# Second attention: h moved by 64 bytes in SBUF, from 256 to 192 bytes modulo 512 before its weights

## The chip, the cores and the metric

One NeuronCore of a Trainium2 chip runs the program. The metric is the device time of one execution in microseconds; the figure for a kernel is the median of its runs. The profile is of one more execution, taken by the hardware profiler.

## What is computed

Two transformer blocks in a row over 128 sequences of 64 tokens with 256 features (8192 tokens), all in float32.

```python
# block 0: attention with 16 heads of 16, then an MLP of width 1024, both gated by a condition
x = x + gate_msa * attention0(modulate(layernorm(x)))
x = x + gate_mlp * (gelu(modulate(layernorm(x)) @ fc1.T + b) @ fc2.T + b)
# block 1: the attention that the change touches, 16 heads of 64
h = ln(x, ln1_g, ln1_b) + shift
q, k, v = (h @ Wqkv.T).split(3)              # 256 -> 3 x 1024
q, k = ln(q, qn_g, qn_b), ln(k, kn_g, kn_b)  # over each head's 64
x = x + softmax(q @ k.T / 8) @ v @ Wout.T
# then 8 experts that each choose 1024 tokens: gate, top-k, MLP of width 1024, added back
```

## The kernel before

The 8192 tokens are 64 tiles of 128 tokens (two sequences a tile) that stay in SBUF. The stages follow each other: the first attention, the first MLP (16 groups of 4 tiles), the second attention (64 tiles), routing, and the experts. Each engine has its own program, with the loops over tiles written as a software pipeline, and semaphores between them.

A float32 product is made of three matmuls: both operands are split into a high part of type float32r and the rest (`_hi`, `_lo`), and `split_product` (lines 128 to 130) issues low by high, high by low, high by high into the same PSUM bank; `split_sum` (lines 136 to 138) does the same for sums that share a bank. For each matmul TensorE first loads one operand of 128 columns, the stationary one, and then streams the other, the moving one. The profile shows the load as PEld and the stream as PE, both on the line of the matmul.

In the second attention, for tile i, TensorE does, in this order:

1. the query-key product: 4 blocks of 512 columns, each of 2 halves of the 256 features and 3 matmuls (24 matmuls of 128x512). `a1_h_hi` or `a1_h_lo` is stationary, `wqk1_hi` or `wqk1_lo` is moving. Behind the second block stand two transposes of the tile of two turns ago (`a1_xs`, line 1444);
2. the first half of the V product (6 matmuls of 128x512 with h stationary; the moving weights lie in `w_parts`), 8 transposes of the softmax `a1_p` of the tile before (line 1496), the second half of V (6 more);
3. attention times V for the tile before: 64 matmuls of 64x64 with `a1_PT` and `a1_vs` (line 1512);
4. 16 transposes of the normalised q and k `a1_qk` (line 1453), 4 small matmuls with the expert gate (`a1_xsT`, `wgate`);
5. the output projection of the tile before: 24 matmuls of 128x256, `a1_o_hi` or `a1_o_lo` stationary, the output weights in `w_parts` moving; inside it two transposes for the next tile's h (line 1460) and the 64 matmuls of 64x64 of this tile's scores (line 1436, `a1_qT` and `a1_kT`).

VectorE normalises, subtracts the maximum, splits h and o and so on; ScalarE squares, takes exponentials and copies out of PSUM; GpSimd takes the inverse roots.

SBUF tensors are laid out by `Mem.sb` in the order of the calls, one behind another in each partition, each start rounded up to 32 bytes. Tensors whose names end in `_apart` are read by nothing; they only push what follows them. Sizes in bytes a partition, in order, from the weights to h: `w_parts` 32768, two tables of 1024, `wqk1_hi` and `wqk1_lo` 16384 each, `wgate` 64, `qn`, `kn` 32 each, `a1_xhat` 1024, four small tensors of 32 each, `a1_hT` 1024, then `a1_h_hi` and `a1_h_lo` of 1024 each, `a1_sq` 8192, three of 128, `a1_qk` 8192. Behind these the first MLP and the second attention lay their own tensors in the same space: the MLP first `m0_apart`, `m0_b2` 1024, `m0_xhat` and `m0_hT` 4096 each, `m0_h_hi` and `m0_h_lo` 4096 each, `m0_u`, `m0_u_hi` and `m0_u_lo` 8192 each; the attention `a1_qT` and `a1_kT` 4096 each, `a1_vs` 8192, `a1_p` 4096, `a1_mx`, `a1_sm`, `a1_rs` 64 each, `a1_PT` 4096, `a1_o_hi` and `a1_o_lo` 4096 each, `a1_xs` and `a1_xsT` 1024 each, `a1_wout` 8192. In front of `w_parts` lie `pair_hi` and `pair_lo` 4096 each (the MLP's h of every other group), `tokens_apart` 192 and the tokens 65536.

Of the kernel before, what the change touches and what calls it, by code (L numbers as in the profile page):

```python
# [10 lines left out]
F32R = mybir.dt.float32r  # L11
# [5 lines left out]
P = 128  # L17
# [4 lines left out]
H = 16  # L22
# [3 lines left out]
V1 = H * HD1  # L26
# [114 lines left out]
class Mem:  # L141


    def __init__(self, nc, ctx):
        self.nc, self.ctx, self.sems = nc, ctx, []
# [42 lines left out]
class AttentionStart:  # L188
# [7 lines left out]
    def __init__(self, m):  # L196
        self.xhat = m.sb("a1_xhat", [P, D])
        self.st = m.sb("a1_st", [P, 6])
        self.mv = m.sb("a1_mv", [P, 2])
        self.veps = m.sb("a1_veps", [P, 1])  # L200
        self.rstd = m.sb("a1_rstd", [P, 1])
        self.hT = m.sb("a1_hT", [P, DC, P])
        self.h_hi, self.h_lo = m.sb("a1_h_hi", [P, DC, P], F32R), m.sb("a1_h_lo", [P, DC, P], F32R)
        self.sq = m.sb("a1_sq", [P, QK1])
        self.ss, self.vq, self.rq = (m.sb("a1_" + n, [P, 2 * H]) for n in ("ss", "vq", "rq"))
        self.qk = m.sb("a1_qk", [P, QK1])
        self.wv = self.sq[:, :].rearrange("p (c n) -> p c n", c=DC)
        self.gates = self.qk[:, 0:GT * D].rearrange("p (k d) -> p k d", k=GT)
        self.gated = [self.gates[:, 2 * n:2 * n + 2, :] for n in range(2)]
        self.tmps = [self.qk[:, (GT + 2 * n) * D:(GT + 2 * n + 2) * D].rearrange("p (k d) -> p k d", k=2) for n in range(2)]  # L210
        self.s = {n: m.sem("a1_" + n) for n in self.NAMES}


def attention0_phase(nc, a, g):

    with ExitStack() as ctx:
# [13 lines left out]
        rs = m.sb("a0_rs", [P, H])  # L230
        PT = late[:, 0:H * P].rearrange("p (n j q) -> p n j q", n=2, j=H // 2)
        o_sb = m.sb("a0_o", [P, D])
# [115 lines left out]
        def scalar(act):  # L348
            def step(i, has, turn):
                def turned_out(n):  # L350
                    act.wait_ge(s["pT"], 2 * (i - 4) + n + 1)
                    nc.scalar.copy(PT[:, turn % 2, 4 * n:4 * n + 4, :].rearrange("p j q -> p (j q)"),
                                   b_pt[:, :]).then_inc(s["pT_out"], 1)
# [326 lines left out]
        def tensor(pe):  # L680
# [12 lines left out]
            def step(i, has, turn):  # L693
# [34 lines left out]
                if has(-5):  # L728
# [5 lines left out]
                    for j in range(H // 2):  # L734
                        for b in range(2):
                            toks = slice(b * S, (b + 1) * S)
                            last = nc.tensor.matmul(b_o[toks, 2 * j * HV:2 * (j + 1) * HV],
                                                    PT[:, (turn - 5) % 2, j, toks],
                                                    g.vm[:, (turn - 5) % VB, b, j, :], start=True, stop=True)
# [94 lines left out]
def mlp0_phase(nc, a, g):  # L834

    with ExitStack() as ctx:
        m = Mem(nc, ctx)
        start = g.mlp
        b1, st, mv, veps, rstd = start.b1, start.st, start.mv, start.veps, start.rstd
        m.sb("m0_apart", [P, 48])  # L840
        b2 = m.sb("m0_b2", [P, D])
        xhat = m.sb("m0_xhat", [P, GT, D])
        hT = m.sb("m0_hT", [P, DC, GTOK])
# [318 lines left out]
def attention1_phase(nc, a, out, g):  # L1162

    with ExitStack() as ctx:
        m = Mem(nc, ctx)
# [4 lines left out]
        qT, kT = m.sb("a1_qT", [P, H // 2, P]), m.sb("a1_kT", [P, H // 2, P])  # L1170
        vs = m.sb("a1_vs", [P, 2, 2, V1 // 2])
        pr = m.sb("a1_p", [P, H, S])
        mx = m.sb("a1_mx", [P, H])
        sm = m.sb("a1_sm", [P, H])
        rs = m.sb("a1_rs", [P, H])
        PT = m.sb("a1_PT", [P, H // 2, P])
        o_hi, o_lo = (m.sb("a1_o_" + n, [P, V1], F32R) for n in ("hi", "lo"))
        xs = m.sb("a1_xs", [P, D])
        xsT = m.sb("a1_xsT", [P, DC, P])
        wout = m.sb("a1_wout", [P, H // 2, D])  # L1180
# [25 lines left out]
        def scalar(act):  # L1206
            def step(i, has, turn):
# [33 lines left out]
                if has(-1):  # L1241
                    for n in range(2):
                        act.wait_ge(s[f"pT{n}"], i)
                        nc.scalar.copy(PT[:, 4 * n:4 * n + 4, :].rearrange("p j q -> p (j q)"), b_b[n][:, :])\
                            .then_inc(s["pT_out"], 1)
# [176 lines left out]
        def tensor(pe):  # L1422
            def step(i, has, turn):
# [76 lines left out]
                if has(-1):  # L1500
# [4 lines left out]
                    for mm in range(4):  # L1505
                        for b in range(2):
                            toks = slice(b * S, (b + 1) * S)
                            for c in range(2):
                                for r in range(2):
# [3 lines left out]
                                        b_b[r][c * HD1:(c + 1) * HD1, mm * P + b * S:mm * P + (b + 1) * S],  # L1513
                                        vs[keys, (turn - 1) % 2, b, j * HD1:(j + 1) * HD1], PT[keys, j, toks],
                                        start=True, stop=True)
# [665 lines left out]
def program(nc, a, out, phases=9):  # L2181
    with ExitStack() as ctx:
# [12 lines left out]
        with ExitStack() as ctx0:  # L2195
# [29 lines left out]
            g.qn, g.kn = (m0.sb(n, [P, 2])[:, :] for n in ("qn", "kn"))  # L2225
            g.att = AttentionStart(m0)
            mlp = mlp0_phase(nc, a, g)
            second = attention1_phase(nc, a, out, g)
            with nc.Block() as block:
                @block.sync  # L2230
# [157 lines left out]
```

## Time and profile before

| | |
|---|---|
| timed runs | 2416.98, 2419.65, 2421.07 us; median 2419.65 |
| the profiled execution | span 2416.7 us from its first to its last instruction; no other time of it is listed |
| TensorE busy | 2303.5 us of the span (95%), 24912 matmuls |
| weight loads busy | 2044.4 us (85%) |
| VectorE, ScalarE, GpSimd busy | 1986.6, 1475.3, 1036.8 us |
| granted TensorE clock, mean | 0.969 of full speed |
| second attention on TensorE | from 814.1 to 1933.1 us |

A busy TensorE in this table is a matmul in flight, and matmuls are pipelined: a matmul of 128x512 is shown with about 0.39 us although the next one begins 0.23 us after it. What such a matmul costs the engine is the distance between the starts of two that follow each other. "Idle" is time of an engine before an instruction, with what released it.

### The profile page before, as it was taken

What the parts mean: (1) busy time and instruction counts of PE and PEld (TensorE: products, weight loads), DVE (VectorE), ACT (ScalarE), POOL (GpSimd) and SP (SyncE); (2) the same over time, 40 slices, a digit from 0 to 9 for tenths busy, and PEclk for the clock granted to TensorE, in tenths of its full rate; (3) what the DMA queues carried; (4) which work ended last, traced back from release to release, by engine and by line L of the source; (5) the groups of instructions that cost most, each with busy time, mean ns of one, the idle gap of its engine ahead of it and who ended that gap; (6) DMA issues with size and microseconds to landing.
All of it is one profiled execution on the core that took longest, in us unless ns stands there. A gap on an engine that the chain in (4) does not pass through costs nothing. (4 is left out here: it accounts for less than half of the span.)

```text
span 2416.7 us, 67172 instructions
## 1 busy us (share of the span) xinstructions
PE 2303.5 (95%) x24912; PEld 2044.4 (85%) x24912; DVE 1986.6 (82%) x3838; ACT 1475.3 (61%) x2919; POOL 1036.8 (43%) x941
## 2 busy tenths in 40 slices
PE   7999999999999899999999999999999828999997
PEld 6888888899999788888888888888888717999996
DVE  8999999767676799999999999999999778666663
ACT  6999998766666455555555555555555454556553
POOL 5888888300000234343434344444434204545544
PEclk9999999999999999999999999999999856999999
DMA  4111110111011000000000000000000022334423
GB/s 146 43 40 42 40 43 24 48 34 33 22 33 33 27 15 18 13 17 13 17 17 13 17 13 17 13 17 13 17 13 17 18 58 71 95 93 86 99 51 35
DMA packets 78721, 89.21 MB, mean 37 GB/s; under 512 B 18481, under 2 KB 72497, under 8 KB 76081
## 3 DMA queue, kind: packets, MB, share of 16 engines
q1 hardware_dynamic: 66352, 71.10, 9.5%
q0 software_dynamic: 12288, 17.05, 4.3%
q8 instruction: 50, 0.82, 0.1%
q14 instruction: 31, 0.25, 0.0%
HBM read 62.42 MB, written 25.69 MB: 36 GB/s over the span
## 5 line engine op out<-in xcount | busy, mean ns | idle before, releaser
L1287 POOL TENSOR_TENSOR a_rq<-a_vq,minus_half 128x8 f32<-128x8 f32 x256 | 417.9, 1642 | 97.3 <-DVE a_vq L1311 97.3
L1230 ACT ACTIVATE a_sq<-a_bqk 128x512 f32<-128x512 f32 x256 | 152.6, 597 | 404.6 <-PE a_bqk L130 402.1
L1282 POOL TENSOR_TENSOR a_rstd<-a_veps,minus_half 128x1 f32<-128x1 f32 x63 | 34.8, 552 | 564.3 <-DVE a_veps L1358 564.3
L128 PE MATMUL a_bqk<-wqk_hi,a_h_lo 128*128 128x512 f32 x512 | 207.5, 405 | 3.3 <-DVE a_h_lo L1327 3.3
L130 PE MATMUL a_bqk<-wqk_hi,a_h_hi 128*128 128x512 f32 x512 | 201.0, 393 | 0.0
L129 PE MATMUL a_bqk<-wqk_lo,a_h_hi 128*128 128x512 f32 x512 | 200.9, 392 | 0.0
L1303 DVE TENSOR_TENSOR a_qk<-a_bqk,a_rq 128x512 f32<-128x512 f32 x256 | 175.7, 687 | 30.0 <-POOL a_rq L1287 29.9
L2093 DVE TENSOR_TENSOR e_u_lo<-e_u,e_u_hi 128x512 fp32r<-128x512 f32 x128 | 88.4, 691 | 120.2 <-ACT e_u_hi L1980 120.2
L1975 ACT ACTIVATE e_u<-e_bu,e_b 128x512 f32<-128x512 f32 x128 | 88.2, 689 | 148.1 <-PE e_bu L130 145.6
L1295 DVE TENSOR_REDUCE a_ss<-a_sq 128x8 f32<-128x512 f32 x256 | 173.8, 679 | 2.7 <-ACT a_sq L1230 1.0
L128 PE MATMUL a_bb<-w_parts,a_o_lo 128*128 128x256 f32 x512 | 161.2, 315 | 0.5 <-DVE a_o_lo L1401 0.5
L919 ACT ACTIVATE m_u<-m_bu,m_small 128x512 f32<-128x512 f32 x128 | 88.4, 691 | 118.0 <-PE m_bu L130 116.2
L1064 DVE TENSOR_TENSOR m_u_lo<-m_u,m_u_hi 128x512 fp32r<-128x512 f32 x128 | 88.2, 689 | 82.6 <-ACT m_u_hi L926 82.5
L1215 ACT COPY a_vs<-a_ba 64x512 f32<-64x512 f32 x256 | 148.8, 581 | 5.5 <-PE a_ba L130 0.9
L940 POOL TENSOR_TENSOR m_small<-m_small,minus_half 128x4 f32<-128x4 f32 x14 | 19.7, 1404 | 298.0 <-DVE m_small L958 298.0
L136 PE MATMUL m_by<-w_parts,m_u_lo 128*128 128x256 f32 x512 | 144.4, 282 | 0.0
L136 PE MATMUL e_by<-e_w_hi,e_u_lo 128*128 128x256 f32 x512 | 144.2, 282 | 0.0
L129 PE MATMUL a_bb<-w_parts,a_o_hi 128*128 128x256 f32 x512 | 144.1, 282 | 0.0
L130 PE MATMUL a_bb<-w_parts,a_o_hi 128*128 128x256 f32 x512 | 143.8, 281 | 0.0
L137 PE MATMUL m_by<-w_parts,m_u_hi 128*128 128x256 f32 x512 | 142.5, 278 | 0.0
L137 PE MATMUL e_by<-e_w_lo,e_u_hi 128*128 128x256 f32 x512 | 142.4, 278 | 0.0
L138 PE MATMUL m_by<-w_parts,m_u_hi 128*128 128x256 f32 x512 | 142.2, 278 | 0.0
(335 smaller groups left out, 8040.4 us busy)
## 6 DMA issues: line engine op xcount, KB each, us to landing
a_qk<-gates_of_rows SPq DMA_DIRECT2D x32, 256.0 KB, 4.3
tokens<-a_xs SPq DMA_DIRECT2D x64, 128.0 KB, 1.7
out<-a_xs SPq DMA_DIRECT2D x64, 128.0 KB, 1.7
e_w<-in_fc1s SPq DMA_DIRECT2D x8, 1024.0 KB, 5.0
e_w<-in_fc2s SPq DMA_DIRECT2D x8, 1024.0 KB, 4.8
a_gate<-gates_of_rows SPq DMA_DIRECT2D x122, 64.0 KB, 2.5
X<-in_x SPq DMA_DIRECT2D x56, 128.0 KB, 2.1
wst<-in_qkv_w SPq DMA_DIRECT2D x16, 128.0 KB, 2.5
```

The source lines that it names most:

```text
L128: tensor.matmul(to, w_lo, x_hi, start=start, stop=False)
L129: tensor.matmul(to, w_hi, x_lo, start=False, stop=False)
L130: return tensor.matmul(to, w_hi, x_hi, start=False, stop=stop)
L136: tensor.matmul(to, w_lo, x_hi, start=start, stop=False, skip_group_check=True)
L137: tensor.matmul(to, w_hi, x_lo, start=False, stop=False, skip_group_check=True)
L138: return tensor.matmul(to, w_hi, x_hi, start=False, stop=stop, skip_group_check=True)
L919: nc.scalar.activation(uf[:, n % RING, :], b_u[n % 2][:, :], ACT.Gelu_apprx_tanh, bias=b1[:, n:n + 1]).then_inc(s["gelu"], 1)
L1215: nc.scalar.copy(vs[n * S:(n + 1) * S, turn % 2, b, :], b_a[b * S:(b + 1) * S, n * BK:(n + 1) * BK]).then_inc(s["v_out"], 1)
L1230: nc.scalar.activation(sq[:, n * BK:(n + 1) * BK], b_qk[:, n * BK:(n + 1) * BK], ACT.Square).then_inc(s["sq"], 1)
L1287: nc.gpsimd.tensor_tensor(rq[:, 8 * n:8 * n + 8], vq[:, 8 * n:8 * n + 8], g.mhalf[:, 0:8], ALU.pow).then_inc(s["rq"], 1)
L1295: nc.vector.reduce_sum(ss[:, n * 8:(n + 1) * 8], sq[:, n * BK:(n + 1) * BK].rearrange("p (h d) -> p h d", d=HD1), AX)\
L1303: nc.vector.tensor_tensor(qk[:, n * BK:(n + 1) * BK].rearrange("p (h d) -> p h d", d=HD1), b_qk[:, n * BK:(n + 1) * BK].rearrange("p (h d) ...
```

## The change

An unused tensor of 64 bytes a partition is put in front of `a1_h_hi`, so that it and all behind it start 64 bytes later; `m0_apart` is 64 bytes shorter, so that the tensors of the first MLP stay where they are. In the second attention `a1_PT` goes in front of `a1_mx` and `a1_sm`, and `a1_rs` goes behind `a1_o_lo`, so that `a1_o_hi` and `a1_o_lo` start where they did. No instruction is added, removed or moved.

```diff
@@ AttentionStart
         self.hT = m.sb("a1_hT", [P, DC, P])
+        m.sb("a1_products_apart", [P, 16])
         self.h_hi, self.h_lo = m.sb("a1_h_hi", [P, DC, P], F32R), m.sb("a1_h_lo", [P, DC, P], F32R)
@@ mlp0_phase
-        m.sb("m0_apart", [P, 48])
+        m.sb("m0_apart", [P, 32])
         b2 = m.sb("m0_b2", [P, D])
@@ attention1_phase
         pr = m.sb("a1_p", [P, H, S])
+        PT = m.sb("a1_PT", [P, H // 2, P])
         mx = m.sb("a1_mx", [P, H])
         sm = m.sb("a1_sm", [P, H])
+        o_hi, o_lo = (m.sb("a1_o_" + n, [P, V1], F32R) for n in ("hi", "lo"))
         rs = m.sb("a1_rs", [P, H])
-        PT = m.sb("a1_PT", [P, H // 2, P])
-        o_hi, o_lo = (m.sb("a1_o_" + n, [P, V1], F32R) for n in ("hi", "lo"))
         xs = m.sb("a1_xs", [P, D])
```

## Rows read from the trace of the kernel before

**Rows 1.** The page: the span, and the busiest engine with its share.
```profile
span 2416.7 us, 67172 instructions
PE 2303.5 (95%) x24912; PEld 2044.4 (85%) x24912; DVE 1986.6 (82%) x3838; ACT 1475.3 (61%) x2919; POOL 1036.8 (43%) x941
```

**Rows 2.** Windows: busy time by engine in second attention's loop, first MLP.
```profile
865.00:1909.00 1044.00, 1044.00 (x13430) 913.67 (x13429) 947.79 (x1767) 557.20 (x978) 431.47 (x304) 1.00 0.05 15
447.00:810.00 363.00, 363.00 (x2395) 330.51 (x2393) 246.18 (x522) 239.68 (x496) 22.74 (x19) 1.00 0.11 32
```

**Rows 3.** Waits from 1000 to 1900 us: TensorE's only row.
```profile
PEld a_bb L1512 <- issue: 18.7, 53, 0.4
```

**Rows 4.** Timeline of PE, one tile, second attention: start us, us, instruction.
```profile
1503.93 0.40 PE L128 MATMUL a_bqk<-wqk_hi,a_h_lo 128*128 128x512 f32 x1
...
1505.09 0.39 PE L130 MATMUL a_bqk<-wqk_hi,a_h_hi 128*128 128x512 f32 x1
...
1506.45 0.39 PE L130 MATMUL a_bqk<-wqk_hi,a_h_hi 128*128 128x512 f32 x1
1506.68 0.38 PE L1444 MATMUL a_bb<-consts_sb,a_xs 128*128 128x128 f32 x2
...
1507.13 0.40 PE L129 MATMUL a_bqk<-wqk_lo,a_h_hi 128*128 128x512 f32 x1
...
1509.22 0.39 PE L129 MATMUL a_bqk<-wqk_lo,a_h_hi 128*128 128x512 f32 x1
...
1511.04 1.03 PE L1496 MATMUL a_bb<-consts_sb,a_p 128*128 128x128 f32 x8
...
1512.14 0.40 PE L129 MATMUL a_ba<-w_parts,a_h_hi 128*128 128x512 f32 x1
...
1513.06 0.39 PE L130 MATMUL a_ba<-w_parts,a_h_hi 128*128 128x512 f32 x1
...
1521.03 0.40 PE L128 MATMUL a_bqk<-wqk_hi,a_h_lo 128*128 128x512 f32 x1
```

**Rows 5.** Timeline of PE in the first MLP, 24 matmuls.
```profile
500.99 0.28 PE L136 MATMUL m_by<-w_parts,m_u_lo 128*128 128x256 f32 x1
...
501.59 0.28 PE L138 MATMUL m_by<-w_parts,m_u_hi 128*128 128x256 f32 x1
...
502.38 0.39 PE L128 MATMUL m_bu<-pair_hi,w_parts 128*128 128x512 f32 x1
...
503.75 0.28 PE L136 MATMUL m_by<-w_parts,m_u_lo 128*128 128x256 f32 x1
```

**Rows 6.** Timeline of PE: output projection of the second attention.
```profile
1501.35 0.28 PE L129 MATMUL a_bb<-w_parts,a_o_hi 128*128 128x256 f32 x1
...
1501.82 0.28 PE L130 MATMUL a_bb<-w_parts,a_o_hi 128*128 128x256 f32 x1
...
1503.34 0.28 PE L129 MATMUL a_bb<-w_parts,a_o_hi 128*128 128x256 f32 x1
...
1516.84 0.28 PE L129 MATMUL a_bb<-w_parts,a_o_hi 128*128 128x256 f32 x1
...
1517.20 0.28 PE L129 MATMUL a_bb<-w_parts,a_o_hi 128*128 128x256 f32 x1
...
1517.99 0.28 PE L130 MATMUL a_bb<-w_parts,a_o_hi 128*128 128x256 f32 x1
```

**Rows 7.** Groups of PE instructions: xcount | busy us, mean ns | idle before.
```profile
L1453 PE MATMUL a_bqk<-consts_sb,a_qk 128*128 128x128 f32 x1024 | 126.6, 276 | 2.9 <-DVE a_qk L1303 2.8
...
L1436 PE MATMUL a_ba<-a_kT,a_qT 64*64 64x64 f32 x4096 | 75.2, 223 | 1.2 <-DVE a_kT L1405 1.2
L1512 PE MATMUL a_bb<-a_PT,a_vs 64*64 64x64 f32 x4096 | 75.2, 223 | 0.8 <-ACT a_PT L1244 0.8
...
L1444 PE MATMUL a_bb<-consts_sb,a_xs 128*128 128x128 f32 x128 | 24.5, 272 | 2.6 <-DVE a_xs L1354 2.6
```

**Rows 8.** Timeline of DVE in the same tile.
```profile
1509.38 1.23 DVE L1372 TENSOR_TENSOR a_p<-a_p,a_rs 128x1024 f32<-128x1024 f32 x1
```

## The prediction

> **What bounds the kernel.** I read the page first: TensorE is busy for 2303.5 of 2416.7 us, every other engine less [rows 1]. Since the change touches one stage, I then read the windows of that stage. In 1044 us of the second attention's loop TensorE is busy for all of the 1044, at a granted clock of 1.00 (the 2.4 GHz level); VectorE, the next, for 947.8 [rows 2]. The list of waits agrees: over 900 us of the loop TensorE waits for no other engine, only 18.7 us for its own issue in front of the 64x64 matmuls [rows 3]. So the stage runs at the pace of TensorE's own stream: 1503.93 to 1521.03 is one tile, 17.10 us [rows 4], and 64 tiles take 1.1 ms. What a matmul costs is then not its shown 0.39 us but the distance to the start of the next one, read from the timeline.
>
> **What the change can touch.** Take the start of the moving weights as zero modulo 512: between `w_parts`, `wqk1_hi` and `wqk1_lo` lie only multiples of 512, so all have that residue. From `wqk1_lo` to `a1_h_hi` lie 64 + 2x32 + 4x32 = 256 bytes beside multiples of 512: h stands at 256, the weights 256 further. The 64 bytes added put it at 320, the weights 192 further. `a1_o_hi` stands at 256 + 3x128 + 3x64 = 832, that is 320, before, and at 320 + 384 + 2x64 = 832 after, the same. The MLP's h and u stand at 320 (832, by `m0_apart`) before and after. So 36 matmuls a tile (24 for query-key, 12 for V), 2304 in all, get another distance between the h that is loaded and the weights that stream meanwhile; and 320 is one that the trace shows already, in the output projection and in the MLP.
>
> **Cost before, step by step.** Start to start, the 36 matmuls of one shape go at more than one pace [rows 4]. From 1503.93, 5 take 1.16 us (232 ns each); from 1505.09, 6 take 1.36 (226.7 each), and the last before the transposes 230. From 1507.13, 9 take 2.09 (232.2 each), then 8 take 1.82 (227.5). From 1512.14, 4 take 0.92 (230). So each of the three stretches enters slow, for 5, 9 or 10 and 4 matmuls, and settles at 226.7 if it is long enough. Counted over 226.7, the stretches lose 27 + 3, 50 + 6 and 13 ns: 99 ns for 33 matmuls. For the three others (two behind transposes, one before the 64x64 matmuls) I take the same mean, 3 ns: 108 ns a tile, times 64 is 6.9 us. This is the most that a better distance gives if the settled pace stays.
>
> Does it stay? At 320, with 256 moving columns, the settled pace is 7 matmuls in 0.79 us, 113 ns, in the MLP (from 501.59) [rows 5] and in the output projection (from 1517.20) [rows 6]: for 512 columns 226, the same as the settled 226.7 at 256. The pace goes with the columns, not with the distance, and I keep it.
>
> **Cost after.** At 320 the entries are there too. The MLP's second product: 5 matmuls from 500.99 take 0.60 us, 120 each, 7 over 113: 35 ns an entry [rows 5]. The output projection: 3 from 1516.84 take 0.36, 21 ns an entry; its two shorter batches go at 117.5 (4 in 0.47 from 1501.35) and 118 (5 in 0.59 from 1503.34 to 1503.93) and end unsettled [rows 4, 6]. Each matmul has one load of 128 columns, whether 256 or 512 stream, so I price the entry by matmul and not by column: three entries at 21 to 35 ns are 63 to 105 ns, in the middle 84, against 99 now. That is 15 ns a tile, 1.0 us in all. The bounds are all entries gone, -6.9 us, and none of the 36 settled: at the slowest stretch seen, 5.5 ns over, 36 x 5.5 = 198, which is 90 more than 108, +5.8 us. At the 118 of the unsettled batches (4.7 over) it would be 169, +3.9 us. I take the middle entry, since both settling and entering are seen at 320 with the same roles (a loaded operand at 320, weights moving).
>
> One row speaks more directly on 512 columns, though with the roles exchanged (weights loaded, h at 320 moving): the MLP's first product, 6 in 1.37 us from 502.38, 228 to 229 each [rows 5]. Some 2 ns over 226.7 is 60 to 80 ns a tile, also close to the 108 of now.
>
> **The edits beside h.** All else behind h moves by 64 bytes, but `a1_PT` moves back by 128: from 192 past `a1_vs` to 0. Scores run at distance 0 already, since `a1_qT` and `a1_kT` lie 4096 apart: 4096 matmuls of the same form, 75.2 us, 223 ns, against 75.2 and 223 of attention times V at 192 [rows 7]. I count this at nothing; were it 1 ns each, 4 us. The transposed tiles `a1_qk` and `a1_xs` stand 192 from each other and show 276 and 272 ns [rows 7]; the difference comes with the waiting first ones, and I count the 64 bytes there, and at the small gate product, at nothing. Other engines' operands move by 64 bytes in 32-byte steps; they don't set the pace (VectorE has 96 us of room in 1044 [rows 2]). Even the largest gain, 0.11 us a tile, meets no wait: the nearest, the softmax, is ready at 1510.61 and used at 1511.04, 0.43 us later [rows 4, 8]; if that cover went, transposes would wait. No queue and no DMA changes.
>
> **Sum.** The profiled execution's span of 2416.7 us less 1.0 is 2415.7. The median of the runs is 2.95 above that span, so I say 2418.7. A measurement here tells about 0.2%, 4.8 us, from no change, which is 76 ns a tile.
>
> **Rivals.**
> (a) The distance has no part in it. The slow entries come from the way the loads fall into step behind transposes and shorter matmuls, and not from addresses. For it: entries occur at 256 and at 320 alike [rows 5, 6]. Against it: matmuls of one shape and one pair of tensors differ by 5 ns within a stretch without any wait. The time is then 2419.65.
> The Trainium skill (TensorE: Matmul & The Clock Gate, Step-by-step: what each phase is for) says that TensorE has two independent read ports, so that loading the next weights takes nothing from the running matmul; by it the change is worth nothing at all. The uneven paces above don't fit a stream that nothing disturbs, but no row yet ties them to an address.
> (b) At 320 the 512-column matmuls settle at once, because half of each stream has no load beside it. Then nearly all 108 ns go: 2412.8. It counts as faster only if 76 of the 108 go. Against it: five entries at 320, none without loss.
> (c) They never settle at 320: +5.8 us, 2425.5, slower. It decides from a mean of 5.1 ns over 226.7, (108 + 76) / 36. For it: two of three batches of the output projection end unsettled; against it: these are short, and lose 4.7.
> (d) The settled pace itself is a loss by the distance: a column each cycle at 2.4 GHz would be 213.3 for 512, so 36 x 16.4 ns, 38 us, 2382. Against it: the same pace per column at two distances.
> The same page (Back-to-back issue gap) gives N / 2.4 + 2.5 ns, 215.8 for 512 columns; by it the sum would be 32 us, an estimate. The settled rows show 226.7.
>
> **Chances.** Forecast (entries a little cheaper, or otherwise within 4.8 us) 0.36; (a) 0.22; (b) 0.22; (c) 0.17; (d) 0.03. So faster 0.25, same 0.58, slower 0.17. The range takes in (b) and (c), and 1.5 us of the runs' own spread at both ends: 2411 to 2427. It leaves out (d). The forecast's own range, by 63 and 169 ns a tile, is 2417.3 to 2423.6.
>
> **What would show it.** In the new timeline: starts of the 36 matmuls at 226.7 when settled, and how many at each of the three entries are over 230; the tile's period between 17.05 and 17.16 us; the projection's 113, and the 64x64 matmuls' 75.2 us, unchanged. A settled pace below 225, a period under 17.02 or over 17.18, or a row of waits of TensorE for another engine would make the prediction wrong.

## The result: slower, and the profile after

The changed kernel takes 2424.77 us (median of 7 runs) against 2418.86 of the kernel before (7 runs): ratio 1.0029, 95% interval 1.0019 to 1.0038. It is slower, by what rival (c) gave, "they never settle at 320", where I had said 2418.7 and no change that a measurement can tell. The profiled execution has a span of 2422.0 us and a time of 2423.85.

The page after, span and busy engines [answers rows 1], and the window of the second attention's loop with its columns as in [rows 2]:

```profile
span 2422.0 us, 67172 instructions
PE 2310.5 (95%) x24912; PEld 2044.1 (84%) x24912; DVE 1989.8 (82%) x3838; ACT 1476.0 (61%) x2919; POOL 1036.6 (43%) x941
```

```profile
865.00:1909.00 1044.00, 1044.00 (x13326) 907.32 (x13325) 945.43 (x1756) 552.49 (x969) 427.34 (x302) 1.00 0.05 15
```

TensorE is busy throughout as before, at the same granted clock of 1.00, and gets through 13326 matmuls in 1044 us where it got through 13430. It still waits for no other engine; its only row in the waits from 1000 to 1900 us is the old one [rows 3]:

```profile
PEld a_bb L1513 <- issue: 19.3, 53, 0.4
```

So the time went into the pace of TensorE's own stream. The timeline of PE over one tile after (start us, us, instruction), the answer to [rows 4]:

```profile
1506.37 0.28 PE L128 MATMUL a_bb<-w_parts,a_o_lo 128*128 128x256 f32 x1
...
1506.71 0.39 PE L128 MATMUL a_bqk<-wqk_hi,a_h_lo 128*128 128x512 f32 x1
1506.93 0.40 PE L129 MATMUL a_bqk<-wqk_lo,a_h_hi 128*128 128x512 f32 x1
...
1509.27 0.39 PE L130 MATMUL a_bqk<-wqk_hi,a_h_hi 128*128 128x512 f32 x1
...
1510.19 0.39 PE L130 MATMUL a_bqk<-wqk_hi,a_h_hi 128*128 128x512 f32 x1
...
1513.69 0.41 PE L130 MATMUL a_ba<-w_parts,a_h_hi 128*128 128x512 f32 x1
...
1515.04 0.39 PE L129 MATMUL a_ba<-w_parts,a_h_hi 128*128 128x512 f32 x1
...
1515.97 0.39 PE L130 MATMUL a_ba<-w_parts,a_h_hi 128*128 128x512 f32 x1
...
1523.92 0.39 PE L128 MATMUL a_bqk<-wqk_hi,a_h_lo 128*128 128x512 f32 x1
```

The tile takes 1506.71 to 1523.92, 17.21 us, against 17.10, to the nanosecond 113 ns more; times 64 that is 7.2 us. The medians differ by 5.91 us, and the interval allows 4.6 to 9.2, so the tiles account for the loss. From 1506.93, 10 matmuls take 2.34 us, 234 ns each; from 1510.19, 15 take 3.50, 233.3; from 1515.04, 4 take 0.93. These no longer settle at 226.7. The rows round to 10 ns; the trace's own starts show two beats (a beat is the time from one start to the next), 231 and 236 ns, that alternate through most of each stretch. The output projection, whose o did not move, reaches its settled pace: 3 matmuls from 1506.37 take 0.34, 113 ns.

The 64x64 matmuls of scores and of attention times V, the second now with both operands on one residue, cost what they did [rows 7]:

```profile
L1437 PE MATMUL a_ba<-a_kT,a_qT 64*64 64x64 f32 x4096 | 75.1, 223 | 1.2 <-DVE a_kT L1406 1.2
L1513 PE MATMUL a_bb<-a_PT,a_vs 64*64 64x64 f32 x4096 | 75.1, 223 | 0.8 <-ACT a_PT L1245 0.8
```

### The profile page after: what moved, and what is told of

It is laid out like the page before. It is cut to its first block and busy times, and to the rows that moved or that the text cites. A ratio compares the mean times of both kernels' runs of the same rounds, so it can differ in the third digit from the quotient of the medians.

```text
span 2422.0 us, 67172 instructions
## 1 busy us (share of the span) xinstructions
PE 2310.5 (95%) x24912; PEld 2044.1 (84%) x24912; DVE 1989.8 (82%) x3838; ACT 1476.0 (61%) x2919; POOL 1036.6 (43%) x941
```

## The experiments

Theory 1: the distance between the loaded h and the weights that stream decides the pace. Theory 2: one of the other tensors that moved does. Theory 3: it is the place of h itself. "Distance" below is the start of the loaded operand less the start of the streamed one; the weights of a product with h start at 0 modulo 512, so a place of h is also its distance. "The tile" is the median time between the starts of successive tiles, over 59 of them. Except for two timings each run is one execution. Whole times of single executions scatter by several us (h320 and h64 below have the same tile, and 2426.51 and 2432.14 us); the tile repeats within 2 ns, but for single early tiles, so it shows much smaller differences.

### h alone (h320)

A distance is set by moving small tensors of the other engines from in front of h to behind it or back, so that every other operand of TensorE stays; `a1_hT` and `a1_sq`, which TensorE doesn't read, go with h.

```diff
         self.st = m.sb("a1_st", [P, 6])
         self.mv = m.sb("a1_mv", [P, 2])
-        self.veps = m.sb("a1_veps", [P, 1])
-        self.rstd = m.sb("a1_rstd", [P, 1])
+        self.ss = m.sb("a1_ss", [P, 2 * H])
...
         self.sq = m.sb("a1_sq", [P, QK1])
-        self.ss, self.vq, self.rq = (m.sb("a1_" + n, [P, 2 * H]) for n in ("ss", "vq", "rq"))
+        self.veps = m.sb("a1_veps", [P, 1])
+        self.rstd = m.sb("a1_rstd", [P, 1])
+        self.vq = m.sb("a1_vq", [P, 2 * H])
+        self.rq = m.sb("a1_rq", [P, 2 * H])
```

> h alone at 320 (weights 192 further), every other operand of TensorE where it is before. Theory 1, the distance from h to the weights decides: the 36 matmuls alternate 236 and 231 ns as in the changed kernel, the tile takes 17.21 us. Theory 2, one of the other tensors that moved decides (PT on the residue of vs, the transposed tiles): 17.10 us, settled pace 226.7. Theory 3, it is h's own place and not the distance: 17.21 us too.

Measured: 2426.51 us against 2419.43, the tile 17.247 us. Its timeline of PE:

```profile
1508.16 0.40 PE L128 MATMUL a_bqk<-wqk_hi,a_h_lo 128*128 128x512 f32 x1
...
1511.66 0.39 PE L130 MATMUL a_bqk<-wqk_hi,a_h_hi 128*128 128x512 f32 x1
...
1515.16 0.39 PE L130 MATMUL a_ba<-w_parts,a_h_hi 128*128 128x512 f32 x1
...
1525.41 0.40 PE L128 MATMUL a_bqk<-wqk_hi,a_h_lo 128*128 128x512 f32 x1
```

15 matmuls take 3.50 us, 233.3 each, as in the changed kernel. h alone costs 147 ns a tile, more than the whole change (113).

### All but h (others)

```diff
 # against the changed kernel
-        m.sb("a1_products_apart", [P, 16])
         self.h_hi, self.h_lo = ...
+        m.sb("a1_products_apart", [P, 16])
```

> The changed kernel with the 64 bytes behind h instead of in front of it: h stays at 256, all other tensors are where the change put them. Theories 1 and 3: 17.10 us a tile. Theory 2: 17.21 us.

Measured: 2419.36 us, the tile 17.047 us, 53 ns under the kernel before.

```profile
1506.44 0.40 PE L128 MATMUL a_bqk<-wqk_hi,a_h_lo 128*128 128x512 f32 x1
...
1507.60 0.39 PE L130 MATMUL a_bqk<-wqk_hi,a_h_hi 128*128 128x512 f32 x1
...
1508.96 0.39 PE L130 MATMUL a_bqk<-wqk_hi,a_h_hi 128*128 128x512 f32 x1
...
1523.49 0.40 PE L128 MATMUL a_bqk<-wqk_hi,a_h_lo 128*128 128x512 f32 x1
```

From 1507.60, 6 matmuls take 1.36: h at 256 settles at 226.7 again. Theory 2 falls: the other moves gain, which no theory had said. With h's 147 they make 94 of the 113 ns. Summed start to start by product, h320 puts 151 ns on the 36 products with h and takes 4 off the output projection; `others` takes 16 off the 36 and 37 off the projection; the change puts 134 on the 36 and takes 20 off the projection. From `others` to the changed kernel the 36 thus take 150 ns more, as in h320, and the projection 17 more, although its operands lie where they did: its first batch runs at 115 ns from the second matmul on in `others`, and comes to 114 only at the fifth in the changed kernel. So nearly all of the other 19 ns lie there.

### The weights moved after h (wqk64)

```diff
 # against the changed kernel
+            m0.sb("wqk1_apart", [P, 16])
             g.wq_hi, g.wq_lo = ...
...
-        m.sb("a1_products_apart", [P, 16])
```

> The changed kernel with the 64 bytes in front of the query-key weights: h is at its new place, 256 from the query-key weights again and 320 from the V weights. Theory 1: the 24 query-key matmuls settle at 226.7 ns as before the change, the 12 of V alternate 231 and 236; a tile takes 17.13 to 17.17 us. Theory 3, h's own place: all 36 alternate, 17.21 us. Theory 2: 17.21 us, but with the query-key matmuls settled.

Measured: 2419.97 us, the tile 17.133 us.

```profile
1504.70 0.39 PE L128 MATMUL a_bqk<-wqk_hi,a_h_lo 128*128 128x512 f32 x1
...
1506.52 0.39 PE L130 MATMUL a_bqk<-wqk_hi,a_h_hi 128*128 128x512 f32 x1
...
1509.74 0.39 PE L128 MATMUL a_ba<-w_parts,a_h_lo 128*128 128x512 f32 x1
...
1511.14 1.03 PE L1496 MATMUL a_bb<-consts_sb,a_p 128*128 128x128 f32 x8
```

h lies where the change put it; of TensorE's other operands `wgate` and `a1_xhat` lie 64 bytes further. The products of h with the query-key weights, at a distance of 256 again, settle (8 from 1504.70 in 1.82 us by the rounded rows, 226.6 each by the trace's own starts); those with the V weights, at 320, don't (6 in 1.40, 233.3). Theory 3 falls, theory 1 stands: it is the distance of the pair. V goes steadily at 233 to 234 here and not in two beats, with the same mean.

### The distances one by one (h192, h384, h128, h64, h0, h288, h224)

The edit is that of h320, with other small tensors moved.

> h alone at 192, so that the streamed weights lie 320 further than what is loaded, as in the MLP's first product (weights loaded, its h streamed 320 further). Theory 1, if only the distance from the loaded to the streamed operand counts: the MLP's three paces 227, 229, 231 ns, 229.2 in the mean, 2.5 over 226.7, so 90 ns a tile against 108 before, 17.08 us. Theory 3 gives no number. If the distance has no part in it: 17.10 us.

> h alone at 384 (weights 128 further). Theory 1a, 256 is the best because it is the farthest from the same residue, and each step away costs: over 320's 17.247 us a tile. Theory 1b, each distance has a settled pattern of its own, good or bad, in no order: any from 17.0 to 17.3 us, 16 ns x 36 at most over the settled 226.7.

> h alone at 128 (weights 384 further). Theory 1a: slower than 192's 17.153 us, about as 384 if the two directions are alike. Theory 1b: a pattern of its own.

> h alone at 64 (weights 448 further). Theory 1a: slower still, 36 x 10 to 16 ns over the settled pace, 17.35 to 17.55 us. Theory 1b: a pattern of its own.

> h alone at 0, on the residue of its weights. Theory 1a: the slowest of all distances. Theory 1b: a pattern of its own; if the steps from 256 to 320 and 192 are the only ones that hurt, 17.0 to 17.1 us.

> h alone at 288, half a step between 256 (17.100 us, settles) and 320 (17.247, never settles). Theory 1c, that the distance counts modulo 256 in steps of 64: one of these two patterns, or a mean between them, 17.10 to 17.25 us. If the fine position counts too: a pattern not seen so far.

> h alone at 224, half a step between 192 (17.153 us) and 256 (17.100). Theory 1c: 17.10 to 17.15 us. If the fine position counts too: a pattern not seen so far, which at the best settles at once, 17.00 us.

| h at | run, us | the tile, us | pace of the 36 in ns, once it repeats |
|---|---|---|---|
| 256 (before) | 2418.03 to 2419.43, one run beside each group | 17.100 | 226.7 |
| 0 | 2418.28 | 17.100 | 226.7, the same entries |
| 320 | 2426.51 | 17.247 | 231, 236 by turns |
| 64 | 2432.14 | 17.247 | 231, 236 by turns |
| 384 | 2429.23 | 17.220 | seven beats from 228 to 241, mean 232.4 |
| 128 | 2430.27 | 17.220 | the same seven |
| 192 | 2420.84 | 17.153 | first stretch 233; then 226, 229, 232 by turns |
| 288 | 2426.96 | 17.260 | 233 to 234 in the first stretch, then 232, 235 |
| 224 | 2428.17 | 17.240 | 231, 235, 233, 234 by turns |

h192 from its second matmul on, then h0 in its first stretch:

```profile
1505.41 0.40 PE L129 MATMUL a_bqk<-wqk_lo,a_h_hi 128*128 128x512 f32 x1
...
1507.97 0.38 PE L1446 MATMUL a_bb<-consts_sb,a_xs 128*128 128x128 f32 x2
...
1509.35 0.39 PE L130 MATMUL a_bqk<-wqk_hi,a_h_hi 128*128 128x512 f32 x1
...
1512.10 0.39 PE L130 MATMUL a_ba<-w_parts,a_h_hi 128*128 128x512 f32 x1
```

```profile
1505.86 0.39 PE L130 MATMUL a_bqk<-wqk_hi,a_h_hi 128*128 128x512 f32 x1
...
1507.22 0.39 PE L130 MATMUL a_bqk<-wqk_hi,a_h_hi 128*128 128x512 f32 x1
```

The same 15 matmuls of query-key and V in h64 (as in h320 above), h128 and h384:

```profile
1517.13 0.39 PE L130 MATMUL a_bqk<-wqk_hi,a_h_hi 128*128 128x512 f32 x1
...
1520.62 0.39 PE L130 MATMUL a_ba<-w_parts,a_h_hi 128*128 128x512 f32 x1
```

```profile
1516.59 0.39 PE L130 MATMUL a_bqk<-wqk_hi,a_h_hi 128*128 128x512 f32 x1
...
1520.08 0.40 PE L130 MATMUL a_ba<-w_parts,a_h_hi 128*128 128x512 f32 x1
```

```profile
1513.96 0.39 PE L130 MATMUL a_bqk<-wqk_hi,a_h_hi 128*128 128x512 f32 x1
...
1517.44 0.40 PE L130 MATMUL a_ba<-w_parts,a_h_hi 128*128 128x512 f32 x1
```

Two distances that differ by 256 have the same tile and, within 1 or 2 ns, the same sequence of paces: 0 and 256, 64 and 320, 128 and 384. So what counts here is the distance modulo 256, and the change went from 0 to 64. Theory 1a falls with h0, which is not the slowest but shares the best tile with 256. Theory 1b holds: each distance has its own repeating pattern, and of the distances tried only 0 modulo 256 reaches 226.7. Theory 1c falls with h288 and h224: 32 bytes give patterns of their own, and both tiles are slower than those of the two neighbours.

h192 was half right: 12 matmuls from 1509.35 take 2.75 us, 229.2 each, the three paces of the MLP's first product [rows 5], as theory 1 says of the same distance (the MLP loads weights at 0 and streams h at 320, and 0 less 320 is 192 modulo 256); but the first stretch stays in a second pattern of that distance, 11 matmuls in 2.56 us, 233 each, which is some 46 of the 73 ns between 17.153 and 17.08. Its trace also has the other case, the third tile, then the end of the projection ahead of the tile shown above:

```profile
853.05 0.28 PE L128 MATMUL a_bb<-w_parts,a_o_lo 128*128 128x256 f32 x1
...
853.39 0.39 PE L128 MATMUL a_bqk<-wqk_hi,a_h_lo 128*128 128x512 f32 x1
...
855.91 0.40 PE L130 MATMUL a_bqk<-wqk_hi,a_h_hi 128*128 128x512 f32 x1
```

```profile
1504.70 0.28 PE L130 MATMUL a_bb<-w_parts,a_o_hi 128*128 128x256 f32 x1
...
1505.17 0.40 PE L128 MATMUL a_bqk<-wqk_hi,a_h_lo 128*128 128x512 f32 x1
```

In the third tile the projection ahead had settled (3 in 0.34, 113 each), the first stretch of h went at 229 (11 in 2.52), and the tile took 17.108; in the later one the projection ahead went at 118 (4 in 0.47). So at one distance either pattern can come, and here it went with the pace of what ran just before. That it is the cause was not tried by a run of its own.

The tile holds such effects on other products too. In h384, h128 and h288 the long batch of the output projection, with o and its weights unmoved, doesn't come down to 113:

```profile
1506.28 0.28 PE L129 MATMUL a_bb<-w_parts,a_o_hi 128*128 128x256 f32 x1
...
1507.46 0.28 PE L130 MATMUL a_bb<-w_parts,a_o_hi 128*128 128x256 f32 x1
```

These 10 of h384 take 1.18 us, 118 each; the projection makes 13 of the 120 ns by which that tile is over the kernel before, and the 36 products with h make 106.

### The distance of o, and the width (others_o256, after_256cols)

```diff
 # others_o256, against others
         PT = m.sb("a1_PT", [P, H // 2, P])
         mx = m.sb("a1_mx", [P, H])
-        sm = m.sb("a1_sm", [P, H])
         o_hi, o_lo = ...
+        sm = m.sb("a1_sm", [P, H])
 # after_256cols, against the changed kernel; the same in values(n)
-                        cols = slice(n * BK, (n + 1) * BK)
-                        for kc in range(DC):
...
+                        for e in range(2):
+                            cols = slice(n * BK + e * D, n * BK + (e + 1) * D)
+                            for kc in range(DC):
```

> h stays at 256, the other tensors where the change put them, but o at 256 too (one tensor of 64 bytes less in front of it). If 256 is the better distance for the output projection as well, its 24 matmuls, 3127 ns a tile in the kernel with o at 320, lose up to 24 x 2 ns, and the tile goes from 17.047 to about 17.00 us. If a product with 256 columns settles as well at 320 as at 256: 17.05 us.

> The changed kernel with the 36 matmuls of 512 columns cut into 72 of 256, each with its own load. If the width is why 320 settles in the output projection and not in the query-key product: settled at 113.3 ns a matmul, 36 x 2 x 113.3 = 8160 ns where the changed kernel takes 36 x 233.3 = 8400, so 17.0 us a tile with its entries. If it is another thing about these operands: 72 x 116.7 or more, 17.2 us or more.

Measured: others_o256 2422.39 us, the tile 17.140, worse than either expectation; after_256cols 2417.61 us, the tile 17.053. The output projection of others_o256, then the first stretch of after_256cols, the end of its V, and its next tile:

```profile
1520.33 0.28 PE L128 MATMUL a_bb<-w_parts,a_o_lo 128*128 128x256 f32 x1
...
1521.41 0.38 PE L1461 MATMUL a_bb<-consts_sb,a_xhat 128*128 128x128 f32 x2
```

```profile
1503.24 0.28 PE L128 MATMUL a_bqk<-wqk_hi,a_h_lo 128*128 128x256 f32 x1
...
1505.96 0.38 PE L1445 MATMUL a_bb<-consts_sb,a_xs 128*128 128x128 f32 x2
...
1511.27 0.28 PE L129 MATMUL a_ba<-w_parts,a_h_hi 128*128 128x256 f32 x1
...
1512.45 0.28 PE L130 MATMUL a_ba<-w_parts,a_h_hi 128*128 128x256 f32 x1
...
1520.29 0.28 PE L128 MATMUL a_bqk<-wqk_hi,a_h_lo 128*128 128x256 f32 x1
```

These two show why 320 was good in one product and bad in the other. With o at 256 the projection, 256 columns wide, goes at a steady 120 ns (9 in 1.08 us); at 320, in `others`, it went at 113. With h at 320 the query-key product cut to 256 columns goes at 113.3 from its first matmul (24 in 2.72 us), where 512 columns went at 233.3 in the same place with the same operands. Which distance is good depends on the columns that stream for each load: of those tried, 256 (0 modulo 256) for 512 columns, 320 (64 modulo 256) for 256. Only these two distances were run with 256 columns. The last V stretch stays at 118 (10 in 1.18), the pace of the short batches of the projection before the change.

### Two versions timed, and one part of the rest (others_timed, cols_timed, xs64)

```diff
 # xs64, against the kernel before
+        m.sb("a1_xs_apart", [P, 16])
         xs = m.sb("a1_xs", [P, D])
```

> The same as others (h at 256, all else where the change put it), timed. From its tile of 17.047 us against 17.100: 64 x 53 ns, 3.4 us under the kernel before, ratio 0.9986. If the tile's gain is lost elsewhere: 1.000.

> The same as after_256cols (the changed kernel with its 36 products cut into 72 of 256 columns), timed. From its tile of 17.053 us against 17.100: 3.0 us under the kernel before, ratio 0.9988, and 10 us under the changed kernel. If the tile's gain is lost elsewhere: 1.000.

> The kernel before with only the last tensors (xs, xsT) 64 bytes further. If the place of xsT, which is loaded just ahead of the output projection, is what gave the first batch of the projection its settled start in the kernel with only the others moved (113 from its second matmul, where before it took four): most of the 53 ns, 17.06 us a tile. If it was PT, p or qk: 17.10 us.

| | median, us | against before (2418.67) | 95% interval |
|---|---|---|---|
| others | 2415.97 | 0.9988 | 0.9979 to 0.9997 |
| changed kernel in 256 columns | 2415.29 | 0.9986 | 0.9977 to 0.9996 |

Both are a little under the kernel before, by 2.7 and 3.4 us where their tiles say 3.4 and 3.0, and both intervals leave out 1, if barely. The changed kernel was timed apart from them, at 2424.77. xs64 (2416.23 us, one execution, the tile 17.087) gives 13 of the 53 ns: the first batch of the projection settles from its third matmul. Which of the other moves gives the other 40 ns stays open.

## Why the prediction was wrong, point by point

- What bounds the stage: right. TensorE's stream alone; no wait appeared, and 64 tiles times 113 ns are 7.2 us, within the interval of the loss.
- Cost before (99 and 9 ns of entries over a settled 226.7): the entries themselves are as read. All patterns seen stay at or over 226.7 in the mean, so the 6.9 us as the most to gain from h also holds as far as tried.
- "Does it stay? ... The pace goes with the columns, not with the distance, and I keep it": this step failed. It compared 512 columns at distance 256 with 256 columns at distance 320, both settled, and concluded that 512 columns settle at 320. Distance and width act together: at 320, 256 columns can settle at 113 and 512 never reached 226.7, but some 233.3; at 256 it is the other way round, 226.7 for 512 columns and 120 for 256 (after_256cols, others_o256). Two things had changed between the rows compared, and the agreement of 113 and 226.7 only said that each pair was at its best pace seen. The prediction's own sign of being wrong, a period over 17.18 us, came: 17.21.
- "Cost after", 84 ns a tile for three entries: it fell with that step. Measured, the 33 matmuls that I had counted go at some 233.3, about 6.6 over the settled pace, 220 ns a tile for h against 99, and the three others 8 more than before; h alone costs 147 a tile (h320), even over the 90 of rival (c).
- The MLP's first product as a second witness (228 to 229): with the roles exchanged its distance is 192 modulo 256, not 64; h192 shows that very pattern. The prediction noted the exchange and used the number all the same.
- The edits beside h, at nothing: right for the 64x64 matmuls (75.1 us each), wrong for the rest, which gains 53 ns a tile by itself (others). The transposed tiles' mean durations did not show it: the gain lies in the matmuls behind them, 37 ns in the output projection and 16 in the products with h.
- Rival (a), that the distance has no part in it, falls with h320 and wqk64. The Trainium skill (TensorE: Matmul & The Clock Gate, Step-by-step: what each phase is for) says that loading the next weights takes no read bandwidth from the running matmul. By that the change was to be worth nothing, and the runs differ: 64 bytes more between loaded and streamed operand change the pace from 226.7 to 233.3 ns, so the measurement decides. That it is read bandwidth which is lost no run shows, nor where the two meet inside TensorE or SBUF; no run streams without loads beside it.
- Rival (b), that they settle at once at 320, falls with the changed kernel. Its reason doesn't fit either: the loads beside these matmuls are shown at 188 ns each, not at half of a 233 ns beat. For rival (d), that 226.7 is itself a loss, nothing was found: no distance tried goes under it.
- Rival (c) had the mechanism and its sign; its price, 90 ns a tile from the slowest stretch of before, was low for h alone (147); it came within 23 ns of the whole change's 113 because the other moves, which (c) put at nothing, took 34 back. That its 2425.5 us lies so near the measured 2424.77 is luck.

## What to carry to other kernels

When two rows are set side by side to say what an address costs, let them differ in the address alone: the width of the streamed operand and which operand is loaded are part of the pattern. In a stage that TensorE fills without a wait, read start to start, look for the pace that repeats, and try a placement by moving tensors that nobody on the path reads; it costs a tile's worth of timeline to see 3 ns a matmul. A good distance for one product need not be one for the next: here, of those tried, 0 modulo 256 for 512 columns, 64 for 256.

## What the runs showed of the hardware

- In these runs the pace of a float32r matmul with a load for each matmul depends on the distance between loaded and streamed operand modulo 256 bytes: 226.7 (distance 0) to some 233.5 ns in the mean for 512 columns; for 256 columns 113.3 at best (118 in some stretches) at 64, and 120 at 0.
- The pattern repeats: tile after tile the same sequence within a nanosecond or two, in cycles of one, two, three, four or seven matmuls, and one distance can hold two patterns (192: 233, or 226, 229, 232; 64: 231 and 236 by turns, or a steady 233 to 234). In h192 the first stretch took one or the other with the pace of the projection just before it, 118 or 113.
- 72 matmuls of 256 columns at 64, each with its load, are not slower than 36 of 512 at 0 modulo 256, at twice the loads: summed start to start, 8.496 us a tile in after_256cols against 8.502 in `others`, where all else lies in the same place (tiles of 17.053 and 17.047).
